# Second attention of a graph layer: destination tiles stationary, rows moving with two columns of ones

### What is the reference?

```python
def rgat_conv(x, W, q, k, b, src, dst, etype, heads, out_ch, n_nodes):
    xr = jnp.einsum('nd,rdf->rnf', x, W)              # 3 relations, 1250 nodes, 768 features
    oi, oj = xr[etype, dst], xr[etype, src]           # 40000 edges
    alpha = jax.nn.leaky_relu(oi @ q + oj @ k, 0.2)
    m = jax.ops.segment_max(alpha, dst, num_segments=n_nodes)
    e = jnp.exp(alpha - m[dst])
    z = jax.ops.segment_sum(e, dst, num_segments=n_nodes)
    a = e / (z[dst] + 1e-16)
    msg = (a[:, :, None] * oj.reshape(-1, heads, out_ch)).reshape(-1, heads * out_ch)
    return jax.ops.segment_sum(msg, dst, num_segments=n_nodes) + b
h = jax.nn.elu(rgat_conv(x, W1, q1, k1, b1, src, dst, edge_type, 4, 192, n))
out = rgat_conv(h, W2, q2, k2, b2, src, dst, edge_type, 1, 768, n)
return _layernorm(x + out)
```

### Which lines change?

The attention weights of a tile of up to 128 destinations are now the stationary operand and the row tile is the moving one, in two halves of 384 features, into two PSUM banks. The result stands in rows, so the copies to SBUF and the transposes are gone. The upper part of the row tile carries columns of ones behind its features, of which two are multiplied in the second half (386 columns), so that the sum of weights comes out beside the result; the running sum on DVE is gone. The columns of ones are written to DRAM once, before the first attention. The groups have 4, 3 and 3 tiles (512, 384 and 354 destinations) instead of four tiles of up to 112 each. All ten slots form one ring, and no tile is kept. The first loads of row tiles wait for one unit of the transform more, since the slots are wider.

```diff
+        XO = 8
+        XW = 2 * (F + XO)
-    CUTS = [(112, 112, 112, 80), (112, 112, 112, 80), (112, 112, 98, 96)]
+    CUTS = [(128, 128, 128, 128), (128, 128, 128), (128, 128, 98)]
...
+    TILE_BANKS = ((0, 1), (2, 7), (4, 5), (6, 3))
+    TILE_PAIR = [(0, 1, 2, 3), (0, 1, 2), (3, 0, 1)]
...
# sync engine, before the first attention
+            for a in range(2):
+                sp.dma_start(xr2_d[:, :, a, F:F + XO].rearrange("n p c -> p n c"), onesf[:, :].unsqueeze(1).broadcast_to([P, RS, XO])).then_inc(S["wide_out"], 16)
...
# ring of row tiles
-        KEPT = [5, 12, 19, 26]
...
+            return s % NX2, s // NX2 + 1
...
# scalar engine
-            def upper_out(g, k0, k1):
...
-                    nc.scalar.activation(oT[:, k, 0:d1 - d0], ps[k][:, 0:d1 - d0], copy).then_inc(S["ot_act"], 1)
...
# tensor engine
-            def rows_out(g, i):
...
-                mm(a[0:d1 - d0, 400:401], zacc[g % 2][:, c:c + d1 - d0], onesf[:, 0:1], start=True, stop=True)
-                for k in range(KT):
-                    last = nc.tensor.transpose((a, b)[k // 3][0:d1 - d0, (k % 3) * P:(k % 3 + 1) * P], oT[:, k, c:c + d1 - d0], ident[:, :])
...
-                    for k in range(KT):
...
-                        for m, (x_, a) in enumerate(((xs[:, k * P:(k + 1) * P], hi), (xs[:, k * P:(k + 1) * P], lo), (xs[:, F + k * P:F + (k + 1) * P], hi))):
-                            last = mm(ps[k][:, 0:w], x_, a, start=j == 0 and m == 0, stop=j == RS - 1 and m == 2)
-                    last.then_inc(S["a_used"], 1)
+                    for i, (d0, d1) in enumerate(SUBS[g]):
+                        c, k = d0 - PARTS[g][0], d1 - d0
+                        banks = tile_banks(g, i)
...
+                            pe.wait_ge(S["o_sum"], M0[q] + TILE_PAIR[q].index(p) + 1)
+                        hi, lo = (v[n % NG][:, c:c + k] for v in (g_hi, g_lo))
+                        for m, (a, x0) in enumerate(((hi, 0), (hi, F + XO), (lo, 0))):
+                            for b in range(2):
+                                wide = HF + 2 if b and x0 == 0 else HF
+                                last = mm(banks[b][0:k, 0:wide], a, xs[:, x0 + b * HF:x0 + b * HF + wide], start=j == 0 and m == 0, stop=j == RS - 1 and m == 2)
...
# vector engine
-                z = zacc[g % 2][:, 0:w]
...
-                    V.tensor_tensor(z, z, v, ALU.add).then_inc(S["z_acc"], 1)
...
+                        if j == ROWS_AT:
+                            for i in range(NS[g - 1]):
+                                rows2(g - 1, i)
+                        if STAT_AT <= j < STAT_AT + NS[g - 1]:
+                            statistics(g - 1, j - STAT_AT)
...
-            for k in range(KT // 2, KT):
-                d0, d1 = PARTS[LAST]
-                V.tensor_copy(oT[:, k, 0:d1 - d0], ps[k][:, 0:d1 - d0]).then_inc(S["ot_dve"], 1)
...
```

More of the change, by code:

```diff
@@ L63, in rgat @@
     DT = NT // 2
-    XW = 2 * F
-    NPART = 3
-    CUTS = [(112, 112, 112, 80), (112, 112, 112, 80), (112, 112, 98, 96)]
-    NSUB = len(CUTS[0])
+    XO = 8
+    XW = 2 * (F + XO)
+    CUTS = [(128, 128, 128, 128), (128, 128, 128), (128, 128, 98)]
+    NPART = len(CUTS)
+    NS = [len(c) for c in CUTS]
+    M0 = [0] + list(itertools.accumulate(NS))
     STARTS = [0] + list(itertools.accumulate(c for cuts in CUTS for c in cuts))
-    SUBS = [[(STARTS[g * NSUB + i], STARTS[g * NSUB + i + 1]) for i in range(NSUB)] for g in range(NPART)]
+    SUBS = [[(STARTS[M0[g] + i], STARTS[M0[g] + i + 1]) for i in range(NS[g])] for g in range(NPART)]
     PARTS = [(s[0][0], s[-1][1]) for s in SUBS]
@@ L83, in rgat @@
     xr_d = nc.dram_tensor("xr_d", [RS, 2, P, XB], F32).ap()
-    xr2_d = nc.dram_tensor("xr2_d", [RS, P, 2, F], F32).ap()
+    xr2_d = nc.dram_tensor("xr2_d", [RS, P, 2, F + XO], F32).ap()
     ab_d = nc.dram_tensor("ab_d", [QC, NP], F32).ap()
@@ L97, in rgat @@
         xT_at = nc.sbuf_base
-        xflat = sb("xT", [P, KT * NP])
-        xT = xflat[:, :].rearrange("p (k s) -> p k s", k=KT)
-        xTt = xflat[:, :].rearrange("p (t k s) -> p t k s", t=NT, k=KT)
+        xflat = sb("xT", [P, NT // 2 * XW])[:, 0:KT * NP]
+        xT = xflat.rearrange("p (k s) -> p k s", k=KT)
+        xTt = xflat.rearrange("p (t k s) -> p t k s", t=NT, k=KT)
         ident = sb("ident", [P, P])
@@ L111, in rgat @@
         arena_at = nc.sbuf_base - ARENA * 4
-        onesf = sb("onesf", [P, 2])
+        onesf = sb("onesf", [P, XO])
         at = [0]
@@ L209, in rgat @@
         AT_W = -(-abr_at // 8) * 8
-        AT_HI, AT_STG, AT_B1, AT_A0 = 0, NT * F, NT * F + F, AT_W
+        AT_HI, AT_STG, AT_A0 = 0, NT // 2 * XW, AT_W
+        AT_B1 = AT_STG + F
         AT_RAW = AT_B1 + WS2[1]
@@ L241, in rgat @@
         g1 = [take(PART) for _ in range(NG)]
-        g2 = [take(PART) for _ in range(2)]
         assert pos[0] <= AT_A1
         pos[0] = AT_RAW
-        zacc = [take(PART) for _ in range(2)]
-        assert pos[0] <= AT_RAW + NP
-        pos[0] = AT_RAW + NP
         g_hi = [take_r(f"g_hi{i}", PART) for i in range(NG)]
@@ L251, in rgat @@
         pos[0] = AT_A1
-        oT = take(KT * PART).rearrange("p (k d) -> p k d", k=KT)
+        g2 = [take(PART) for _ in range(2)]
+        NSUB = max(NS)
         st6 = take(NSUB * 12).rearrange("p (t s) -> p t s", t=NSUB)
         mv = small[:, 40:40 + NSUB * 2].rearrange("p (t s) -> p t s", t=NSUB)
-        xres = [cut(AT_STG + i * F, F) for i in range(NSUB)] + [b1b[:, :]] + [misc[:, i * F:(i + 1) * F] for i in range(2)]
+        xres = [cut(AT_STG + i * F, F) for i in range(4)] + [b1b] + [misc[:, i * F:(i + 1) * F] for i in range(2)]
         NXR = len(xres)
-        assert AT_STG + NSUB * F <= AT_RAW
+        assert AT_STG + 4 * F <= AT_RAW
         x2ring = []
@@ L262, in rgat @@
         NX2 = len(x2ring)
-        KEPT = [5, 12, 19, 26]
-        NRING = NX2 - len(KEPT)
         def x2_slot(s):
[L268 to L278, removed]
+            return s % NX2, s // NX2 + 1
+        LOADS = list(range(NPART * RS))
+        AFTER = {s - NX2: s for s in LOADS[NX2:]}
         FIRST = [s for s in LOADS if s not in AFTER.values()]
         BANK2 = (4, 5, 6, 3)
-        names = """edi_ready ct_final b0_in x2_hi_ready am_ready ah_ready z_acc ot_act o_tr edges_in x_in qv_in bias_in consts x_zero code_ready code_out ranks row_ready rows_in
+        names = """edi_ready wide_out ct_final b0_in x2_hi_ready am_ready ah_ready o_done edges_in x_in qv_in bias_in consts x_zero code_ready code_out ranks row_ready rows_in
         off_ready runs_in run_tr flag_sum flag_tot flag_ready x_tr xt_ready wt_tr wt_ready wq_done wq_ready
@@ L323, in rgat @@
         LAST = NPART - 1
-        OUT_AT = [2, 5, 8, 11]
-        ROWS_AT = [j + 4 for j in OUT_AT]
+        ROWS_AT, STAT_AT, BIAS_AT = 1, 3, 24
+        TILE_BANKS = ((0, 1), (2, 7), (4, 5), (6, 3))
+        TILE_PAIR = [(0, 1, 2, 3), (0, 1, 2), (3, 0, 1)]
         DEV_AT, SCALE_AT, NORM_AT, STORE_AT = 18, 19, 21, 23
@@ L373, in unit_bank, with tile_banks @@
             return ps[BANK2[u % NB2]]
-        def row_banks(g, i):
-            return ((ps[6], ps[7]), (ps[0], ps[1]), (ps[2], ps[3]), (ps[4], ps[5]))[i if g == LAST else 0]
+        def tile_banks(g, i):
+            return [ps[b] for b in TILE_BANKS[TILE_PAIR[g][i]]]
         def group1(g):
@@ L383, in store_out @@
             d0, d1 = SUBS[g][i]
-            sp.wait_ge(S["o_ready"], g * NSUB + i + 1)
-            sp.dma_start(out[d0:d1, :], xres[(g * NSUB + i) % NXR][0:d1 - d0, :]).then_inc(S["o_out"], 16)
+            sp.wait_ge(S["o_ready"], M0[g] + i + 1)
+            sp.dma_start(out[d0:d1, :], xres[(M0[g] + i) % NXR][0:d1 - d0, :]).then_inc(S["o_out"], 16)
         def weights(n):
@@ L501, in load_x2 @@
                             sp.wait_ge(x2_out[p], 16 * len([u for u, (b, t) in enumerate(UNITS) if b // 2 <= s // NT and u % NSTG == p]))
+                if s == 0:
+                    sp.wait_ge(S["wide_out"], 32)
                 sp.dma_start(x2ring[i][:, :].bitcast(F32).rearrange("p (a f) -> p a f", a=2), xr2_d[s % RS]).then_inc(x2_in[i], 16)
@@ L523, in _ @@
                     load_raw(DOT_AT[u - 1] + NRAW)
-                if u in (LASTU[4] + 2, LASTU[4] + 4, LASTU[4] + 6):
+                if u in (LASTU[4] + 3, LASTU[4] + 5, LASTU[4] + 7):
                     for s in range(2):
-                        load_x2(FIRST[u - LASTU[4] - 2 + s])
+                        load_x2(FIRST[u - LASTU[4] - 3 + s])
             sp.wait_ge(S["mk2_step"], RS)
@@ L533, in load_x @@
                 d0, d1 = SUBS[g][i]
-                m = g * NSUB + i
+                m = M0[g] + i
                 if m >= NXR:
-                    sp.wait_ge(S["o_out"], 16 * NSUB * ((m - NXR) // NSUB + 1))
+                    sp.wait_ge(S["o_out"], 16 * NS[0])
                 sp.dma_start(xres[m % NXR][0:d1 - d0, :], x[d0:d1, :]).then_inc(xres_in[m % NXR], 16)
@@ L543, in _ @@
                 if g == 0 and 8 <= j < 8 + 2 * NXR and j % 2 == 0:
[L544 to L547, removed]
```

(97 more changed lines are left out.)

13 lines of the change are left out of this document (4 added, 9 removed).

### Where does the old version spend its time?

One profiled execution on the slowest core, in us unless ns is written; L12 is line 12 of the kernel. 1 busy time (PEld: TensorE's weight loads), 2 busy tenths in 40 slices (PEclk: granted clock), 3 DMA queues, 4 the chain that ended last, 5 costly groups with the idle time before them and its releaser, 6 DMA issues.

```text
span 1354.5 us, 19301 instructions
## 1 busy us (share of the span) xinstructions
PE 1283.6 (95%) x7042; PEld 1158.6 (86%) x7042; DVE 1072.3 (79%) x1447; ACT 769.3 (57%) x1291; POOL 6.5 (0%) x21
## 2 busy tenths in 40 slices
PE   5789999999979999999999999999979999999994
PEld 4787665666659999999999999999979999999994
DVE  3667889999849989989989976868837667867874
ACT  3354453232249979989989964237525445554562
POOL 1000000000000000000000000000000000000000
PEclk9688999999989999999999999999999999999998
DMA  8212013111153333333333225864467766677561
GB/s 288 106 71 83 30 42 122 47 47 47 41 186 109 98 98 98 101 96 98 100 96 94 61 75 175 282 235 159 158 210 289 270 219 200 210 248 237 187 203 45
DMA packets 84952, 188.38 MB, mean 139 GB/s; under 512 B 8189, under 2 KB 59198, under 8 KB 84866
## 3 DMA queue, kind: packets, MB, share of 16 engines
q1 hardware_dynamic: 84674, 186.65, 41.7%
q0 software_dynamic: 192, 0.57, 0.1%
HBM read 147.59 MB, written 39.61 MB: 138 GB/s over the span
## 4 chain that ended last, share of the span: by engine, by line
PE 77%; DVE 13%; ACT 4%; DMA 3%; issue 2%; SPq 0%; DVEq 0%; ACTq 0%
PE ps L1110 23%; PE ps L1055 23%; PE ps L921 14%; PE ps L944 9%; PE ps L965 4%; DVE arena L1235 2%; PE ps L903 2%; DVE arena L1291 2%; DVE arena L1295 1%; ACT arena L703 1%; DMA arena<-in_L_gnn_W 1%; DMA Ct<-in_x 1%; ACT arena L704 1%; DVE ps L1363 1%; DVE arena L1376 1%
## 5 line engine op out<-in xcount | busy, mean ns | idle before, releaser
L1055 PE MATMUL ps<-arena 128*128 128x193 f32 x2400 | 398.3, 328 | 1.8 <-DVE arena L1295 1.5
L1055 PEld LDWEIGHTS ps<-arena 128*128 128x128 f32 x2400 | 393.8, 190 | 4.2 <-DVE arena L1295 3.6
L921 PE MATMUL ps<-arena,xT 128*128 128x384 f32 (+1 forms) x720 | 245.2, 490 | 0.0
L703 ACT ACTIVATE arena<-arena,misc 128x640 f32<-128x640 f32 x240 | 197.1, 821 | 32.8 <-DVE arena L1291 23.4
L921 PEld LDWEIGHTS ps<-arena,xT 128*128 128x128 f32 x720 | 132.4, 191 | 80.4 <-issue 4.6
L704 ACT ACTIVATE arena<-arena,misc 128x640 f32<-128x640 f32 x240 | 195.9, 816 | 0.0
L1291 DVE TENSOR_TENSOR arena<-arena 128x1280 f32<-128x1280 f32 x120 | 178.4, 1487 | 20.3 <-ACT arena L704 18.1
L1295 DVE SCALAR_TENSOR_TENSOR arena<-arena,Ct 128x1280 f32<-128x1280 f32 x120 | 179.2, 1493 | 14.0 <-DVE arena L1291 9.6
L1110 PE MATMUL ps<-g_hi,x2a 128*128 128x416 f32 (+1 forms) x540 | 154.3, 355 | 9.9 <-DVE g_lo L1450 8.5
L1235 DVE SCALAR_TENSOR_TENSOR arena<-arena,misc 128x1250 f32<-128x1250 bf16 x108 | 155.8, 1517 | 2.2 <-ACT arena L642 2.2
L1110 PE MATMUL ps<-g_hi,x2b 128*128 128x416 f32 (+1 forms) x540 | 152.2, 351 | 0.0
(11 more groups left out here) (172 smaller groups left out, 1501.4 us busy)
## 6 DMA issues: line engine op xcount, KB each, us to landing
x2a<-xr_d SPq DMA_DIRECT2D x41, 768.0 KB, 4.5
x2b<-xr_d SPq DMA_DIRECT2D x41, 768.0 KB, 4.4
arena<-xr_d SPq DMA_DIRECT2D x120, 193.0 KB, 2.4
xr_d<-stg SPq DMA_DIRECT2D x60, 384.0 KB, 3.1
arena<-ab_d SPq DMA_DIRECT2D x12, 1280.0 KB, 6.4
arena<-in_L_gnn_W SPq DMA_DIRECT2D x6, 2304.0 KB, 9.2
xr_d<-bb SPq DMA_DIRECT2D x60, 193.0 KB, 2.4
arena<-in_L_gnn_W SPq DMA_DIRECT2D x7, 1152.0 KB, 6.7
```

Of the source, the lines that this page charges most:

```text
L703: nc.scalar.activation(e1[t % 5][:, h, :], abr[:, r, h, :], ACT.Exp, bias=qk1t[:, t, col + R * H:col + R * H + 1])
L921: last = mm(unit1_bank(u)[:, 0:w], xT[:, kt, t * P:(t + 1) * P], v, start=kt == 0, stop=kt == KT - 1)
L1055: last = mm(bank1(g, i)[:, o:o + HD + 1], e1[t % 5][:, h, i * P:(i + 1) * P], xring[t % NX][:, o:o + HD + 1], start=False, stop=True, skip ...
```

### What were the times without the change?

| | |
|---|---|
| median of 3 runs | 1361.34 us (1356.54 to 1362.07) |
| profiled execution, its own time | 1356.26 us |
| its span | 1354.5 us |
| mean granted clock | 0.976 |
| PE busy | 1283.6 us (95%) |
| DVE busy | 1072.3 us (79%) |
| ACT busy | 769.3 us (57%) |
| matmuls of L1110 | first at 1017.2 us, last at 1333.3 us |

### Did it help?

Run time stayed within half a per cent, down by 0.26%.

| | before | after |
|---|---|---|
| median of 20 runs | 1359.57 us | 1355.94 us |
| range | 1355.44 to 1363.08 | 1351.36 to 1360.17 |
| ratio, 95% interval | | 0.9974 [0.9963, 0.9985] |
| span of the profiled execution | 1354.5 us | 1357.6 us |
| DVE busy | 1072.3 us | 1021.0 us |

What follows compares the result with a forecast made beforehand. TensorE was taken to set the second attention's pace. Terms 9 - 8.4 + 1 + 1.5 - 7.5 + 2 gave -2.4 us; leaning a little further, the forecast was 1358.0 us, range 1350 to 1368.

Steps and rivals of the forecast that it cites:

- matmuls, 1800 narrower ones instead of 1620: Second attention: 1620 matmuls, about 303 us, become 1800 of 384 or 386 columns, about 312 us: 9 us more.
- transposes and z products between them: Second attention: z product and six transposes (0.33 + 0.72 us) no longer interrupt matmuls for eight tiles: 8.4 us less.
- changes of group: Second attention: DVE reads three or four tiles from PSUM in one go, delaying its next lower part: 1 us more waiting.
- first step, gap ahead of the stage: Start of the second attention: first step is 512 wide instead of 416, 1.5 us more.
- end: Kernel end: no SBUF copies or transposes, three tiles instead of four, first sum complete while TensorE works: 7.5 us less.
- writes of the columns of ones: Ahead of the first attention's reloads: 7680 packets of 32 bytes fit nearly into five loaded slots (16 us): 2 us more.
- leaned a further 0.9 us: Whole kernel: beyond the terms' sum of -2.4 us, the forecast leaned a little further, to 1358.0 us.
- the pace that I took: Matmuls: 186.9 ns for 416 or 418 columns, 173.2 ns for 384; columns at 2.4 GHz plus 13 ns.
- The way to the other side: Slow small packets and late x tiles in narrow groups starve TensorE 15 us: 1373 us; slower by over 0.5%, chance 0.18.

Runs made afterwards that it cites:

- another edit: Changed kernel with three more writes of the columns of ones to DRAM ahead of the first attention, 30720 packets of 32 bytes instead of 7680: 1366.35 us, ratio 1.0066.

### Why the prediction of 1358.0 us held

The time came out at 1355.94 us, a gain within 0.5%, as forecast. The main cause is the end of the kernel: 8.5 us were gained behind the last matmul, and the second attention and the gap ahead of it gave 6.0 us of it back. The terms, in us:

| | forecast | measured |
|---|---|---|
| matmuls, 1800 narrower ones instead of 1620 | +9 | +9.9 |
| transposes and z products between them | -8.4 | -6.4 |
| changes of group | +1 | +0.4 |
| half clock at the start of the stage | none | +1.2 |
| first step, gap ahead of the stage | +1.5 | +0.9 |
| end | -7.5 | -8.5 |
| writes of the columns of ones | +2 | 0 |
| sum | -2.4 | -2.5 |

The mechanism of the larger terms was right, but that the sum came out is in part luck. On the matmuls, the interruptions and the clock it was 4.1 us too low; on the other four terms it was 4.2 us too high. I then leaned a further 0.9 us without a reason, from a median of three runs, 1361.34 us; over 20 runs the kernel before took 1359.57 us. So the forecast was 3.3 us less and the timing gave 3.6 (4.7 when repeated), where the three stages give 2.5. The transform ahead of them was 0.7 us shorter in this profile of the changed kernel and 0.3 us longer in a second one.

**More columns, fewer interruptions.** I reckoned 9 us more for 1800 matmuls of 384 or 386 columns against 1620 of 416 or 418, and 8.4 us less for the z products and transposes. The first is on the path in full: with 180 matmuls left out of the changed kernel the stage got 31.0 us shorter, 172 ns each. But the pace that I took was too fast: I divided a stretch of 40 us by the records in its window, and a window also counts the records that only reach into it (each lasts about 0.34 us, two matmuls' time; a window of 2 us of the changed kernel has 13 or 14, a quotient of 154 or 143 ns). The starts of the steps show the true pace. After, a wide step of 24 matmuls (start us, us, what), and a narrow one of 18:

```profile
1056.05 0.87 PE L1082 MATMUL ps<-x2b,g_hi 128*128 128x384 f32 x4
...
1060.28 0.87 PE L1082 MATMUL ps<-x2a,g_hi 128*128 128x384 f32 x4
...
1208.12 0.87 PE L1082 MATMUL ps<-x2b,g_hi 128*128 128x384 f32 x4
...
1211.28 0.85 PE L1082 MATMUL ps<-x2a,g_hi 128*128 128x384 f32 x4
```

Before, a step of 18 matmuls of 416 columns:

```profile
1056.00 0.35 PE L1110 MATMUL ps<-g_hi,x2a 128*128 128x416 f32 x1
...
1059.39 0.35 PE L1110 MATMUL ps<-g_hi,x2b 128*128 128x416 f32 x1
```

That is 3.39 / 18 = 188.3 ns before (188.7 over all such steps, 190.0 for 418 columns) and 3.16 / 18 = 175.6 ns after (175.7 over all steps), the columns at 2.4 GHz plus 15 ns; 306.4 us become 316.3, 9.9 us more instead of 9. The stationary operand of the last tile has 98 columns, and the steps of its group still take 3.16 us, as those of the group ahead of it with three tiles of 128. The interruptions were worth less than 8.4 us: 48 more transposes in the kernel before cost 5.1 us, 0.106 us each where I took 0.12, and a z product took 0.13 us where I took 0.33. By the starts of the steps the eight interruptions made the stage 6.4 us longer. So this pair cost 3.5 us where I had 0.6.

**The clock, which the sum left out.** TensorE idles 9.5 us ahead of the stage and is granted 0.50, its level of 1.2 GHz, when it starts again. In the changed kernel's profile it stays there 6.1 us (5.6 in a second profile), in the kernel before 2.9. With the gap filled by matmuls on zeros the clock was 1.00 from the start and the stage 2.5 to 2.7 us shorter in the changed kernel, 1.4 us in the one before; so the clock's part in the difference of the two profiles is some 1.2 us. It is not fixed by the change: in one profile of the changed kernel with another edit, far ahead of this stage, the half clock lasted only 3.0 us and the stage took 319.8 us. The Trainium skill, "TensorE: Matmul & The Clock Gate", section "Part 1: The HAM clock gate", lists these two states and says that an idle array falls to half rate until it has been busy again, at a point that varies from run to run; the granted clocks of 0.50 and 1.00 agree, and that the half clock lasted 3.0 us in one profile and 6.1 us in another agrees with a point that varies.

**The start.** I put 1.5 us on a wider first step; the gap ahead of the stage grew by 0.9 us and in the second profile by 0.4. The wider step is only 0.3 us of it (5.1 instead of 4.8 us from the landing of the shifts to the first matmul). I did not see what set this gap: the shifts of the attention weights are stored to DRAM and loaded again before the first step, and that small store stands in the DMA queue behind loads of row tiles. It took 8.1 us to land in the changed kernel (7.64 in the second profile), right behind two loads of 776 KB, and 4.87 us in the one before, where it was issued later instead, behind a load whose slot was not free. With one ring of ten slots and nothing else changed, the kernel before got 3 us faster (gap 5.5 instead of 8.8 us). The changed kernel has that ring, but its wider slots come free one unit of the transform later. So the second of these two loads is issued 0.6 us ahead of the store, where with the ring alone it was 3.6 us, and the gain was lost again: with the two loads moved behind the shifts in the changed kernel the store landed within 2.0 us, the gap was 5.8 us and the time 1350.29 us, against 1354.55. The Trainium skill, "DMA: Bandwidth & Descriptors", section "Queues, rings and completion order", says that each DMA engine takes the descriptors of a ring in order; a store that lands later behind larger loads agrees with that.

**The end.** I had 7.5 us less and it was 8.5 (21.2 to 12.7 us), by the reasons given: no copy to SBUF, no transposes, three tiles of 3.0 us instead of four, the first of them begun before the last matmul. That DVE sets this end, from the first complete sum on, was shown by doing the last three steps of the changed kernel tile by tile: DVE began on the first tile 6.0 us ahead of the last matmul instead of 1.7, the end took 8.8 us instead of 12.8, and the time was 3.1 us less.

**The columns of ones and the loads.** I put 2 us on the 7680 packets of 32 bytes; it was nothing, since the first attention kept its 404.8 us. The 2 us did not follow from my own figures either: ten times the 3.0 us of 768 packets is 30 us, far over the 16 us that the loaded slots give. The packets were cheaper than that suggested: they landed within 9 us. They are near the limit, though: with four times as many the first attention took 13.4 us more. The way to the other side, that small packets or the traffic without kept tiles would starve TensorE, did not happen: the stage waited for no load, not even at 333 GB/s with 180 matmuls left out.

**The changes of group.** One burst of DVE over three or four tiles at each change of group was to cost 1 us more waiting. TensorE waited 1.8 us for DVE at the two changes, against 1.4 us for ACT before: 0.4 us more.

### What carries over to other kernels?

Swapping the stationary and the moving operand moves the cost: time goes by the moving columns and a fixed part per matmul, so count both sides before paying for a result that comes out in rows; inside the stage the transposes that it saved (6.4 us) did not pay for the matmuls (9.9 us), and what it bought was the end of the kernel, where copies, transposes and tiles stand one behind another. Take the pace of matmuls from the starts of successive steps, not from the number of records that a window counts. And where a stage starts from a small value that passes through DRAM, look at what stands ahead of that store in its queue: two large loads there cost 4.3 us, about as much as the whole change gained.

### What did the runs show of the hardware that I had not expected?

- A gap of 5.8 us (1010.7 to 1016.5 us, in the changed kernel with the two loads moved behind the shifts) was enough to lose TensorE's full clock: it fell to 0.50 at about 1016 us and rose again about 6 us after the matmuls began; 16 matmuls on zeros kept it at 1.00.
- Writes of 32-byte packets were issued at 3840 in 2.5 us, and 7680 landed within 9 us, cheaper than one load of 16-byte packets had suggested (768 in 3.0 us).
- The start of the first transform lay anywhere from 115.0 to 121.3 us in twelve profiles of the two kernels and their variants, with the same code ahead of it but for the width of one constant tile. Over the first 100 us the mean granted clock was 0.85 and 0.78 in the earliest and the latest of these, so that the comparison of two whole spans misleads by up to 6 us. The eight profiles with the change or a variant of it have a mean of 117.9 us and the four without it 116.2; whether any of that is the change's was not settled, and the timed runs, in which the change gains 3.6 us (4.7 when repeated) where its stages give 3.3, leave little room for it.
